# Preamble of a one-core transformer layer: bias additions and W1 subtractions in another order, more dummy matmuls

**Profiler page.** How to read it: one execution, slowest core, us unless ns; L and a number is a source line. 1 busy time by engine, 2 the same in 40 slices (tenths; PEclk the granted TensorE clock), 3 DMA queues, 4 the chain that set the end, 5 groups by cost and what they waited for, 6 DMA issues and landing times.

```text
span 907.9 us, 10784 instructions
## 1 busy us (share of the span) xinstructions
PE 889.7 (98%) x3488; PEld 602.2 (66%) x3488; DVE 832.1 (92%) x1264; ACT 709.6 (78%) x822; POOL 628.3 (69%) x605
## 2 busy tenths in 40 slices
PE   6899999999999999999999999999999999999998
PEld 5566666667666666766667666666766766666664
DVE  5798989999998999999999898999999999998996
ACT  2677888787878878788787888878787886878884
POOL 3577677786766777577776767778577677846754
PEclk9899999999999999999999999999999999999999
DMA  7654353534435254352535435353452525424351
GB/s 227 192 116 83 70 116 69 129 71 102 96 70 114 62 127 93 73 111 62 128 69 118 103 61 114 70 124 74 94 105 65 125 55 129 93 47 85 67 105 35
DMA packets 35371, 87.32 MB, mean 96 GB/s; under 512 B 4221, under 2 KB 14529, under 8 KB 35314
## 3 DMA queue, kind: packets, MB, share of 16 engines
q0 software_dynamic: 18752, 66.33, 35.6%
q1 hardware_dynamic: 16562, 20.30, 7.1%
HBM read 29.47 MB, written 6.82 MB: 40 GB/s over the span
## 4 chain that ended last, share of the span: by engine, by line
PE 92%; DVE 3%; POOL 1%; DMA 1%; issue 1%; ACT 1%; DVEq 0%; POOLq 0%; ACTq 0%
PE acc L929 35%; PE z L834 13%; PE z L836 13%; PE z L835 13%; PE acc L835 3%; PE acc L836 3%; PE acc L834 3%; PE even L841 2%; DVE ring L715 2%; PE odd L893 1%; PE even L862 1%; PE odd L876 1%; PE odd L878 1%; PE odd L877 1%; PE odd L862 1%
## 5 line engine op out<-in xcount | busy, mean ns | idle before, releaser
L522 ACT ACTIVATE ring<-ring,cols 128x1024 f32<-128x1024 f32 x512 | 572.9, 1144 | 150.4 <-DVE ring L715 150.1
L715 DVE TENSOR_TENSOR ring<-z,w_raw 128x1024 f32<-128x1024 f32 x512 | 603.7, 1214 | 34.8 <-DMA ring<-ring 11.9
L415 POOL TENSOR_TENSOR ring<-ring 128x512 f32<-128x512 f32 x318 | 441.3, 1428 | 200.5 <-ACT ring L522 108.5
L929 PE MATMUL acc<-ring,w_sb 128*128 128x512 f32 x770 | 391.9, 592 | 0.0
L834 PE MATMUL z<-x_hi,w_hi 128*128 128x512 f32 x512 | 335.2, 655 | 2.0 <-DVE ring L715 1.7
L835 PE MATMUL z<-x_lo,w_hi 128*128 128x512 f32 x512 | 202.8, 396 | 0.0
L836 PE MATMUL z<-x_hi,w_lo 128*128 128x512 f32 x512 | 202.7, 396 | 0.0
L929 PEld LDWEIGHTS acc<-ring,w_sb 128*128 128x128 f32 x770 | 145.1, 188 | 36.8 <-issue 3.1
L834 PEld LDWEIGHTS z<-x_hi,w_hi 128*128 128x128 f32 x512 | 97.6, 191 | 83.3 <-issue 57.2
L835 PEld LDWEIGHTS z<-x_lo,w_hi 128*128 128x128 f32 x512 | 97.8, 191 | 74.6 <-issue 71.2
L627 DVE TENSOR_TENSOR s_lo<-ring,s_hi 128x512 fp32r<-128x512 f32 x127 | 115.1, 906 | 5.9 <-ACT s_hi L482 5.9
(11 more groups left out here) (129 smaller groups left out, 563.9 us busy)
## 6 DMA issues: line engine op xcount, KB each, us to landing
ring<-ring POOLq DMA_DIRECT2D x96, 512.0 KB, 4.6
w_raw<-gate_by_token SPq DMA_DIRECT2D x15, 512.0 KB, 3.6
out_h<-w_raw SPq DMA_DIRECT2D x15, 256.0 KB, 2.3
row_q_k_v_by_id<-ring SPq DMA_DIRECT2D x5, 448.0 KB
w_raw<-in_L_ffn_W SPq DMA_DIRECT2D x1, 2048.0 KB, 8.3
rows<-row_q_k_v_by_id,ids_now POOLq DMA_INDIRECT x60
ring<-in_L_tok_pe SPq DMA_DIRECT2D x2, 280.0 KB
row_q_k_v_by_id<-ring SPq DMA_DIRECT2D x5, 52.0 KB
```

What stands on the lines that cost most here:

```text
L415: pool.tensor_tensor(sum_slot(c), sum_slot(c), part_slot(c), ALU.add).then_inc(s_ok, 1)
L522: act.activation(both_slots(c), both_slots(c), ACT.Gelu, bias=b1_col[:, c:c + 1]).then_inc(g_ok, 1)
L715: dve.tensor_tensor(both_slots(c), both, gate_all[:, par], ALU.mult).then_inc(zs_ok, 1)
L929: mm = te.matmul(acc[par][:], w2_sb[:, c, :], sum_slot(c), **ends)
```

**Timings so far.**

| what | before |
|---|---|
| median of 3 runs | 910.01 us (910.0 to 910.19) |
| profiled execution: its own time, span | 909.7 us, 907.9 us |
| TensorE busy; VectorE; ScalarE; GpSimd | 98%; 92%; 78%; 69% of the span |
| granted clock of TensorE, 20 to 40 us; 50 us to the end | 0.84; 1.00 |
| a 128x128x512 pass at 35.53 us; at 40.50 us | 0.63 us; 0.39 us |
| ten dummy passes of 128x128x128 at 28.71 us | 1.28 us together |
| TensorE busy in 40 to 50, 50 to 60, 60 to 70 us | 8.37, 9.29, 9.32 us of 10 |
| VectorE busy in the same stretches | 9.22, 8.66, 9.97 us of 10 |
| first scale of block 0 begins | 40.78 us |
| last idle time of TensorE in block 0 | 0.45 us, ahead of 85.26 us |

**Computes.**

```python
h = pe[x]                                       # 32 x 256 ids below 1250, d = 128
h = h + attn(layernorm(h), W, b)                # q, k, v = layernorm(h) @ W + b; decay within pairs and over them
xn = layernorm(h)
top_p = top_k(softmax(xn @ Wg), 2); top_p = top_p / sum(top_p)
for i in range(2):
    w_in = xn * top_p[..., i:i+1]
    g = gelu(einsum('btd,edf->ebtf', w_in, W1) + b1)     # 8 experts x 512
    out += einsum('ebtf,efd->btd', g, W2) + sum(b2)
return h + out
```

**Patch.** The low parts of experts 4 to 7 are no longer made in the preamble but in block 0, after the scales of chunks 8, 12, 16 and 20; those of experts 1 and 2 are made after xn instead of ahead of it, and that of expert 3 after the gates. GpSimd adds two bias pairs ahead of rstd instead of three, and the other three only once xn is complete; the power for the gates (`exps`) comes after them and after the ids of the next block are taken. On ScalarE the high part of W2 comes ahead of those of experts 4 to 7. TensorE has six dummy matmuls instead of five ahead of the transposes of xn, and two new ones behind them. In block 0 the attention and the norm of block 1 come one chunk later.

```diff
-FIRST_POOL_AT = dict(POOL_AT, rstd=14, exp=22)
-FIRST_DVE_AT = dict(DVE_AT, att0=8, att1=9, att2=10, h_mid=13, stats=14, moments=15, x_lo=21, top=23, gate=25)
-FIRST_ACT_AT = dict(ACT_AT, q=4, k=5, norm=16, x_hi=19, gate_rows=26)
-FIRST_PE_AT = dict(PE_AT, q=7, k=8, scores0=10, scores1=11, attended=14, xT=21, logits=24, gate_rows=28)
+FIRST_POOL_AT = dict(POOL_AT, rstd=15, exp=22)
+FIRST_DVE_AT = dict(DVE_AT, att0=9, att1=10, att2=11, h_mid=14, stats=15, moments=16, x_lo=21, top=23, gate=25)
+FIRST_ACT_AT = dict(ACT_AT, q=5, k=6, norm=17, x_hi=19, gate_rows=26)
+FIRST_PE_AT = dict(PE_AT, q=8, k=9, scores0=11, scores1=12, attended=15, xT=21, logits=24, gate_rows=28)
 FIRST_SPREAD = 1
+W1_LOW_FIRST = 4
+W1_LOW_AT = (8, 12, 16, 20)
...
-WARM_BETWEEN = 5
+WARM_BETWEEN = 6
...
@@ GpSimd, preamble
-            for j in range(0, 3 * TAB_STORE, TAB_STORE):
+            for j in range(0, 2 * TAB_STORE, TAB_STORE):
                 add_bias(j)
             rstd_of(moments_ok, var_eps_ok, rstd_ok, 0)
-            for j in range(3 * TAB_STORE, tab_tiles, TAB_STORE):
+            pool.wait_ge(x_normed, TILES)
+            for j in range(2 * TAB_STORE, tab_tiles, TAB_STORE):
                 add_bias(j)
-            exps(0)
             pool.wait_ge(ids_ok, 1)
             take_ids(1)
             await_ids(1)
+            exps(0)
             pool.wait_ge(tab_stored, 16 * len(TAB_PARTS) * (tab_tiles // TAB_STORE))
@@ ScalarE, preamble
             x_high(0, 0)
-            w1_high(range(4, EXPERTS))
             act.wait_ge(b2_twice_ok, 1)
             act.wait_ge(w2_in, 16)
             round_off(w2_hi[:], ...)
+            w1_high(range(4, EXPERTS))
             copy(gate_all[:, 0, 1, :], acc[1], first_gates_psum, 1, first_gates_ok)
@@ VectorE, preamble
             moments(moments_ok)
-            w1_low(range(1, 3))
             dve.wait_ge(rstd_ok, 1)
             for t in range(TILES):
                 dve.tensor_scalar(xn[:, t, :], ...)
-            w1_low(range(3, 4))
+            w1_low(range(1, 3))
             low(x_lo[:, 0], even[:], x_hi[:, 0], x_hi_ok, 1, x_lo_ok)
             await_logits(0)
             top_two(0)
             dve.wait_ge(top_ok, TILES)
             dve.tensor_tensor(top_rel[:], top[:, :, 1], top[:, :, 0], ALU.subtract).then_inc(top_rel_ok, 1)
-            w1_low(range(4, 6))
             gates(0)
-            w1_low(range(6, EXPERTS))
             low(w2_lo[:], ...)
+            w1_low(range(3, W1_LOW_FIRST))
@@ VectorE, body of a block
                     scale(b, par, c)
+                    if first(b) and c in W1_LOW_AT:
+                        w1_low(range(W1_LOW_FIRST + W1_LOW_AT.index(c), W1_LOW_FIRST + W1_LOW_AT.index(c) + 1))
@@ TensorE, preamble
             te.wait_ge(x_normed, TILES)
             x_turn(0)
+            keep_warm(z[0], 2)
             logit(0)
```

**Forecast.** TensorE never idles from about 85 us on, so the preamble and block 0 move the end: -3.2 us to the first scale + 1.8 for subtractions = -1.4, giving 908.6 us, with 907.0 to 910.3 holding it 8 times in 10.

**Effect.** New time over old: 1.0035, so close to no change.

The changed kernel takes 912.84 us (median of 7 runs, 911.76 to 913.86), against 910.01 us before: a ratio of 1.0035, interval 1.0023 to 1.0047. It is 2.8 us slower.

A forecast was written before the change was run, and what follows sets the result against it.

The forecast's parts named there:

- The gain of the preamble: Preamble chain to block 0's first scale: scale about 3.2 us sooner; 2.2 if the spread still meets the lower clock.
- rstd: GpSimd in the preamble: without VectorE's two W1 subtractions beside it, 1.01 us instead of 1.34.
- xn: Preamble, without bias additions beside it: 1.11 us instead of 1.94; it ends about 1.5 us sooner.
- the power: Preamble, after the top two: runs without subtractions beside it, 1.0 us instead of 1.40.
- the spread: Preamble, ahead of the gate copies: 2.08 us at the lower clock, some 1.1 us at the higher.
- the logits: Preamble, after the transposes: another 0.7 us saved if the dummies keep the clock up.
- The cost of the subtractions: Block 0, VectorE: four at 0.63 us each, three of them coming back as TensorE's idle time, 1.8 us.
- case for slower: Preamble and block 0: power held up, spread at lower clock, all subtractions returned, GpSimd's sums slowed; -1.2 + 2.4, about 911.2 us.
- one was taken to be hidden: Block 0: the fourth subtraction falls where VectorE waited 0.93 us for ScalarE.
- a hold-up of the power: Preamble, in the strongest argument for slower: the three late bias additions end after the top two and delay the power.

**Why the prediction missed: the way lost behind the first scale.**

**The main cause of the slower kernel is the four W1 subtractions in block 0.** Without them the changed kernel took 909.75 us instead of 912.84: they cost 3.1 us, more than the whole loss of 2.8. Put into the kernel before, with the shifted tables, they made it 914.03 us, and the shifted tables alone 911.40: 2.6 us. With the bias additions back in their old place the kernel took 912.35 us with the subtractions and 909.63 without: 2.7 us. Two smaller losses took back most of what the preamble had won.

The forecast was 1.4 us faster, the result 2.8 us slower. Of these 4.2 us the subtractions account for 1.3 (3.1 instead of the forecast 1.8), the late bias additions for 1.6 (from the traces), and the shift of block 1's attention and norm for 1.0 to 1.2. So what failed is the sum: one term too small and two left out.

From the traces, in us (h_mid is the rows of block 0 with the attention added):

| kernel | h_mid of block 0 to first scale | first scale to that of chunk 8 | that to the end |
|---|---|---|---|
| before | 15.09 | 10.75 | 856.4 |
| before, tables shifted | 14.13 | 10.75 | 857.4 |
| before, tables shifted and subtractions in block 0 | 14.56 | 10.76 | 860.0 |
| after | 12.02 | 12.40 | 860.5 |
| after, bias additions as before | 12.70 | 10.77 | 860.0 |
| after, without the subtractions | 12.02 | 12.34 | 857.3 |
| after, without the subtractions, bias additions as before | 13.35 | 10.76 | 857.5 |
| after, without the subtractions, tables as before | 12.01 | 12.69 | 858.1 |

The second column is longer in just those with the late bias additions, by 1.6 to 1.9 us. With the shifted tables the third rises by 1.0 us, and with the subtractions by 2.5 to 3.2 more; the last row, without the shift, has a long wait for the gathers in it. For the change: -3.07 + 1.65 + 1.0 + 3.2 = +2.8 us, as much as the medians differ. That it comes out so exactly is partly chance, as each row is a single execution.

- **The gain of the preamble, forecast at 3.2 us: it came, 3.07 us, but with luck in the number.** rstd took 1.02 us, xn 1.12, the power 1.02, the spread 1.16 instead of 2.08, the logits 1.06 instead of 1.55. Each was forecast from a row of before in which the same operation ran undisturbed, or from passes at the higher clock. But with the shifted tables alone, where the preamble is that of before, the first scale came 14.13 us behind h_mid instead of 15.09: there the logits took 1.06 us and the spread 1.61 without any dummy added. Against that execution the gain is 2.1 us. So about 1 us of the forecast was the clock of the one traced execution.
- **The cost of the subtractions, forecast at 1.8 us: the term that was mis-sized, 3.1 us.** They were priced at 0.63 us each, as in the preamble, and one was taken to be hidden (three make 1.9, not 1.8, which changes little). In block 0 the four took 0.83, 0.89, 2.05 and 0.67 us, 4.4 together. The last began at 77.66 us, behind TensorE's last wait at 77.03, so one was hidden, as forecast. The other three, 3.77 us, each ran into a sum on GpSimd; the timeline of after:

```profile
51.59 1.30 POOL L417 TENSOR_TENSOR ring<-ring 128x512 f32<-128x512 f32 x1 [2.49 <-DMA ring<-ring]
52.60 0.83 DVE L630 TENSOR_TENSOR w_lo<-w_raw,w_hi 128x512 fp32r<-128x512 f32 x1
...
61.84 1.34 POOL L417 TENSOR_TENSOR ring<-ring 128x512 f32<-128x512 f32 x1
62.85 0.89 DVE L630 TENSOR_TENSOR w_lo<-w_raw,w_hi 128x512 fp32r<-128x512 f32 x1
...
70.08 1.70 POOL L417 TENSOR_TENSOR ring<-ring 128x512 f32<-128x512 f32 x1
70.29 2.05 DVE L630 TENSOR_TENSOR w_lo<-w_raw,w_hi 128x512 fp32r<-128x512 f32 x1
...
72.55 2.31 DVE L718 TENSOR_TENSOR ring<-z,w_raw 128x1024 f32<-128x1024 f32 x2
```

  The last of these sums ends at 71.78 us and its subtraction at 72.34, 0.56 us later; the other two end 0.54 and 0.56 us behind theirs. Each looks like a short subtraction that first waits for the sum; what a subtraction lost depended on how much of the sum was left. The Trainium skill ("SBUF — State Buffer", section "Who interferes with whom") states that a VectorE instruction with two SBUF inputs contends with a GpSimd instruction that reads SBUF, and that the order of issue decides which of the two blocks. This trace agrees with it: three times the subtraction was issued second and ended 0.54 to 0.56 us behind the sum. The scales, with one input in PSUM, kept their 1.2 us throughout. The row of the rstd beside the subtractions, 1.34 us against 1.01, had already shown that the price depends on what runs beside; it was used for the gain and not for the cost. The case for slower had GpSimd's sums slowed beside the subtractions; the sum of 1.70 us took 1.71 in the kernel without them.
- **The late bias additions, weighed only as a hold-up of the power in the case for slower: the step that was left out.** They hardly held up the power: it began 0.18 us behind the end of the difference that it needs, against 0.08 us before. They held up the table stores, and with them the gathers for block 1, which stand ahead of GpSimd's first sum in its order: the first gather waited 4.60 us for the stores, the sum by DMA was issued at 46.66 us, and chunk 8, whose scale needs its slot, waited for it. That cost 1.6 us of what the preamble won. With the bias additions as before these 1.6 us were back (10.77 us from the first scale to chunk 8), but xn was at 1.95 us again and the first scale 0.68 us later. The kernel took 912.35 us, 0.5 less than with all of the change, and the difference is not clear of the noise.
- **The shift by one chunk, not priced at all: 1.0 us in the trace, 1.2 in the medians (911.40 with it alone, against 910.25 us).** The attention and norm of block 1 came later, but the transposes of its xn stayed at chunk 21, so TensorE waited 1.35 us for xn and 0.70 for att, neither of which it did before. With the tables put back, and without the subtractions, TensorE waited 3.48 us at chunk 7 for the late gathers, and the kernel took 911.58 us against 909.75 with the shift: the shift is needed once the additions are late.

Not settled: whether all of the preamble's gain would come through with the subtractions out, the tables as before and the bias additions early; these three together were not run. Nor was the change run with the four subtractions left in the preamble, so the 3.1 us are their price in block 0 against not making them at all. That the dummies alone held the clock up isn't shown either. In the kernel after the granted clock was 1.00 from 20 to 40 us, but with the same dummies and xn at 1.95 us again it was 0.83 from 30 to 40 us in one execution and 1.00 in another, and with none of the change but the tables the logits took 1.06 us in one.

**What to carry to other kernels.**

Work moved off a chain isn't free where it lands: price it there, by a row in which its neighbours run, and ask whether that engine is full. When an instruction is made later, follow what waits for it to the end, over stores and gathers and the in-order queue that they stand in, before counting the gain at its old place. In a schedule by chunk numbers, a step that is moved by one chunk is checked against its next reader, if that one keeps its place: here the one chunk cost 1.2 us. And a trace of one execution can hold a lower clock that the next doesn't meet: a gain that is forecast from such rows counts in full only in the executions that do.

**What the runs showed of the hardware.**

- A subtraction of 128x512 floats on VectorE took 0.67 us alone and 2.05 us when it began 0.21 us behind the start of a sum on GpSimd (1.70 us); three of them ended 0.54 to 0.56 us behind the sum beside them.
- Executions that share all their instructions up to h_mid differ there by 1.4 us (25.69 and 27.06 us): two products of 128x512 took 1.09 us at 16.12 us in the one and 1.93 us at 16.29 in the other, with a granted clock of 1.00 and 0.60 from 15 to 17 us. One trace doesn't tell such a difference from the work of a change. The distance from a later landmark takes this one out, but not one behind the landmark: the way from h_mid to the first scale was 15.09 and 14.13 us in the same two.
